# ScalarE's copies, squares and maxima rows of an attention stage cut in two, each half behind another key step, and the first batch's router steps one entry later

## The chip, the cores and the metric

The kernel is one program on one core of a Trainium2 chip. The metric is device time in microseconds (us) of one execution. Five engines work from queues of their own, in order, and wait for each other only by semaphores: TensorE (PE), VectorE (DVE), ScalarE (ACT), GpSimd (POOL) and SyncE (SP, which only issues DMAs).

## What is computed

A graph of 1354 nodes with 128 features goes through four pairs of layers, each with a layer norm ahead and a residual around it. Only the third pair's second half matters here: causal attention with four query heads on two key/value heads of width 32, and behind it a mixture of eight experts of which each node takes two. Cut from the reference:

```python
q = (h @ wq.T).reshape(Bx, Tx, NH, HD).transpose(0, 2, 1, 3)      # NH 4, HD 32; k, v with 2 heads
scores = jnp.einsum('bhtd,bhsd->bhts', q, k) / jnp.sqrt(jnp.float32(HD))
scores = jnp.where(causal[None, None], scores, jnp.float32(-1e+30))
att = jax.nn.softmax(scores, axis=-1)
y = jnp.einsum('bhts,bhsd->bhtd', att, v).transpose(0, 2, 1, 3).reshape(Bx, Tx, Cx)
x = x + y @ wo.T
flat = _rmsnorm(x, ln2_w).reshape(-1, Cx)
probs = jax.nn.softmax(flat @ router_w.T, axis=-1)
tp, ti = jax.lax.top_k(probs, TOPK)                                # TOPK 2 of 8 experts
```

## The kernel before

The nodes lie in 11 tiles of 128, in three batches (`GROUPS`): tiles 0 to 3 and 4 to 7 (512 nodes each) and tiles 8 to 10 (330 nodes). Attention goes batch by batch over the queries. In batch g, for each key/value head v and each key tile kt up to the batch's last, there is a key step for each of the two query heads: TensorE makes the scores with the keys on the partitions (L1018, and L1021 for the causal mask), ScalarE takes the exponential (L1358), and TensorE multiplies by the values beside a block of ones (`values`, L832), so that one bank holds the head's output and its sum of exponentials. The text numbers the steps: step 1.7 is the eighth key step of batch 1. Batch 0 has 16 steps (0.0 to 0.15), batch 1 has 32, batch 2 has 44. The values product of two steps follows one pair of steps later. Scores have two banks and their exponentials four buffers.

The softmax takes each query's maximum off first. The maxima of batch g+1 are made while batch g runs: TensorE makes scores with the queries on the partitions into banks 0 to 2 (L968, L970) and VectorE reduces them (L2041, `mxc`); a product waits until the reduction three before it is done. When all are there VectorE forms their negatives ("minus", L2054 to L2059), TensorE turns these into rows ("rows", L998 for batch 0, L1003 for the others, into bank 7 for batches 0 and 1 and bank 0 for batch 2), and ScalarE copies one row block for each of the four heads beside the queries (L1349). `s_mrow` counts such groups of copies; the first key step of the batch waits for it (L1009).

When a pair of heads is done, ScalarE copies its outputs (L1324) and its sums (L1326) out of the bank (`copy_pair`), four copies of 32 partitions; for two pairs in `sums_on_vector` VectorE copies the sums (L1867). `divide` on VectorE takes the reciprocal of all sums of a batch (L1857) and multiplies (L1858); its place in VectorE's queue is behind the first maximum of the second tile, that of step 1.3, for batch 0, and behind step 2.1 for batch 1. It waits for all copies of the batch (`s_yl`).

Every engine walks the same list `schedule` and does what is its own. The table `early` puts the later steps of a finished batch behind a pair of key steps of the next one: the entry (1, 3) stands behind step 1.7, (g, m) behind step g.(2m+1). The kinds: "normed" (normed rows, VectorE), "out" (output projection `project_out` L841 on TensorE, its sum on VectorE L2002), "squares" (ScalarE, four tiles with their sums of squares, L1223; GpSimd's roots `rms` follow), "token rows" (VectorE), "turn" (TensorE transposes, L853), "split" (ScalarE L1236, VectorE L1707), "route" (router product, L861 and L862), "shift" (logits less their maximum, VectorE L1905 to L1908), "exp" (ScalarE L1287), "choose" 0, 1 and 2 (first expert, L1914 to L1755; second, L1759 to L1755; marks, L1931 to L1943), "rank" (L872, L876), "place" (L1950 to L1957), after which GpSimd sends the rows out to the experts' slots (L1546). "low weights" and GpSimd's L1610 prepare expert weights beside this. The list `tail` follows, with the third batch's same steps and the first expert blocks.

A copy or exponential on ScalarE holds up everything behind it in its queue, and the same is true of VectorE. The functions that the diff touches:

## Time and profile before

| | |
|---|---|
| Timed executions | 768.34, 768.40, 768.85 us (median 768.4) |
| Profiled execution | 765.77 us, its span 763.8 us |
| TensorE busy, granted clock over the span | 635.1 us, 0.944 |
| VectorE, ScalarE, GpSimd busy | 504.7, 376.7, 332.8 us |
| Attention key steps | about 351 to 469 us of the span |

The profile is one execution. A row of a timeline gives start and length in microseconds, engine, line of the kernel, operation, what is written and read, how many instructions were merged, and in brackets the engine's idle time before it and what ended it. A granted clock of 1.00 is 2.4 GHz for TensorE, 0.50 is 1.2 GHz.

### The profile page before, as it was taken

To read this page: it belongs to the slowest core of one execution; us is meant where nothing else is said; L and a number is where in the kernel's file an instruction comes from. 1 tells how busy PE (TensorE), PEld (TensorE's weight loads), DVE (VectorE), ACT (ScalarE), POOL (GpSimd) and SP (SyncE) were. 2 spreads that over 40 slices of the span, in tenths; PEclk is the share of its full clock that TensorE was granted. 3 is DMA by queue.
4 is the path that set the end of the run, shared out by engine and by line. 5 is a ranking of instruction groups with operands and counts; after the bars stand their busy time and mean duration, and the time that the engine had idled before them with its cause. 6 is when DMAs were issued, how large, how long until landed. Compare 5 with 4: busy or idle time off the path is not lost.

```text
span 763.8 us, 12803 instructions
## 1 busy us (share of the span) xinstructions
PE 635.1 (83%) x3534; PEld 489.1 (64%) x3534; DVE 504.7 (66%) x2017; ACT 376.7 (49%) x834; POOL 332.8 (44%) x391
## 2 busy tenths in 40 slices
PE   7893777777777779889879799889969899898997
PEld 6682655555555558676545455779848678676775
DVE  5917899999999994765578665645451655734454
ACT  4404677777776751534555544544311346203564
POOL 2205999999999980352080404354420100210000
PEclk9997899999999999976999978999989899997999
DMA  8966700000000000000140133422172000000011
GB/s 330 355 261 231 263 0 0 0 0 0 0 0 0 0 2 0 14 0 1 38 129 20 47 92 130 145 75 58 39 305 99 4 15 29 18 0 8 21 31 44
DMA packets 25716, 53.49 MB, mean 70 GB/s; under 512 B 5050, under 2 KB 22028, under 8 KB 25036
## 3 DMA queue, kind: packets, MB, share of 16 engines
q1 hardware_dynamic: 24044, 49.62, 18.5%
q0 software_dynamic: 1632, 3.37, 1.3%
q8 instruction: 21, 0.34, 0.2%
q14 instruction: 19, 0.16, 0.1%
HBM read 40.99 MB, written 19.96 MB: 80 GB/s over the span
## 4 chain that ended last, share of the span: by engine, by line
PE 50%; POOL 17%; DVE 13%; issue 11%; ACT 4%; DMA 4%; POOLq 0%; SPq 0%; DVEq 0%; ACTq 0%
POOL rss L1528 13%; POOL work L1523 4%; PE bank L1121 4%; PE bank L1115 4%; PE bank L701 4%; PE bank L832 4%; PE bank L697 3%; PE bank L698 3%; PE bank L968 3%; PE bank L1018 2%; PE bank L929 2%; DMA work<-in_adj_t 2%; PE bank L759 2%; PE bank L760 2%; PE bank L761 2%
## 5 line engine op out<-in xcount | busy, mean ns | idle before, releaser
L732 PE MATMUL bank<-ident,work 128*128 128x128 f32 x330 | 63.7, 298 | 67.2 <-ACT work L1198 64.6
L1523 POOL TENSOR_TENSOR work<-work 128x384 f32<-128x384 f32 x120 | 111.9, 933 | 5.9 <-ACT work L1194 2.4
L726 PE MATMUL bank<-f_m,work 128*128 128x128 f32 x660 | 103.2, 291 | 0.0
L1528 POOL TENSOR_TENSOR rss<-mv,power 128x3 f32<-128x3 f32 x120 | 98.8, 823 | 1.1 <-DVE mv L2302 1.1
L2290 DVE SCALAR_TENSOR_TENSOR work<-bank,rss,f_b 128x128 f32<-128x128 f32 x330 | 94.4, 339 | 5.5 <-POOL rss L1528 4.5
L732 PEld LDWEIGHTS bank<-ident,work 128*128 128x128 f32 x330 | 34.8, 143 | 90.0 <-ACT work L1198 77.6
L726 PEld LDWEIGHTS bank<-f_m,work 128*128 128x128 f32 x660 | 84.3, 194 | 11.5 <-ACT work L1202 7.0
L1194 ACT ACTIVATE work<-work 128x384 f32<-128x384 f32 x120 | 59.5, 496 | 64.9 <-DVE work L2290 58.2
L1421 ACT ACTIVATE work<-bank,pcol 128x512 f32<-128x512 f32 (+1 forms) x84 | 59.5, 725 | 32.1 <-PE bank L761 24.0
L2297 DVE BATCH_NORM_STATS2 stats<-work 128x6 f32<-128x128 f32 x330 | 74.5, 279 | 0.0
L1771 DVE SCALAR_TENSOR_TENSOR x<-bank,wcol,x 128x128 f32<-128x128 f32 x154 | 43.5, 343 | 31.4 <-PE bank L1121 31.3
L2041 DVE TENSOR_REDUCE mxc<-bank 128x1 f32<-128x512 f32 (+4 forms) x84 | 44.1, 567 | 29.5 <-PE bank L968 18.6
L1198 ACT ACTIVATE work<-work 128x384 f32<-128x384 f32 x120 | 57.6, 480 | 0.9 <-POOL work L1523 0.9
L1358 ACT ACTIVATE work<-bank 128x330 f32<-128x330 f32 (+6 forms) x92 | 38.4, 453 | 38.6 <-PE bank L1021 21.6
L1202 ACT ACTIVATE work<-bank 128x384 f32<-128x384 f32 x120 | 53.4, 445 | 0.2 <-PE bank L732 0.2
L1121 PEld LDWEIGHTS bank<-w_both,work 128*128 128x128 f32 x308 | 40.8, 191 | 15.1 <-issue 11.5
L1552 POOL DMA_INDIRECT planes_store<-work x29 | 28.8, 993 | 40.3 <-ACT work L1314 38.8
L2302 DVE BATCH_NORM_AGGREGATE mv<-stats 128x2 f32<-128x9 f32 x330 | 38.0, 168 | 12.4
L1546 POOL DMA_INDIRECT slots_store<-token_rows,place_u x22 | 21.8, 991 | 49.5 <-DVE place_u L1957 43.7
L832 PE MATMUL bank<-work 128*64 128x330 f32 (+6 forms) x184 | 40.5, 519 | 2.7 <-ACT work L1358 2.7
L611 PE MATMUL bank<-adj_hi,ident_r 128*128 128x512 f32 x125 | 33.5, 410 | 9.8 <-DVE mv L1654 6.6
L1121 PE MATMUL bank<-w_both,work 128*128 128x128 f32 x308 | 41.1, 275 | 0.0
(346 smaller groups left out, 1403.4 us busy)
## 6 DMA issues: line engine op xcount, KB each, us to landing
adj_lo_store<-adj_lo SPq DMA_DIRECT2D x1, 7744.0 KB, 21.5
slots_store<-in_slots SPq DMA_DIRECT2D x1, 7735.0 KB, 27.6
work<-in_adj_t SPq DMA_DIRECT2D x10, 704.0 KB, 9.2
adj_lo<-adj_lo_store SPq DMA_DIRECT2D x2, 2816.0 KB, 15.8
w_both<-in_moe_w SPq DMA_DIRECT2D x16, 171.0 KB, 2.4
work<-in_moe_w SPq DMA_DIRECT2D x16, 171.0 KB, 2.4
adj_lo<-adj_lo_store SPq DMA_DIRECT2D x3, 704.0 KB, 6.0
work<-slots_store SPq DMA_DIRECT2D x29, 65.0 KB, 1.8
```

What stands on the lines that cost most here:

```text
L726: last = mm(tile(PS[NF + g], n), tile(R[2], t), f0_m[:], start=True, stop=True)
L732: last = nc.tensor.transpose(tile(PS[g], n), tile(R[0], t), ident[:])
L832: mm(PS[5 + pair % 2][2 * HD * j:2 * HD * (j + 1), o:NODES[g]], VA[:, kt, v, :], PT[(n + j) % 4][:, 0:NODES[g] - o], start=kt == 0, stop=k ...
L1121: last = mm(tile(PS[4 + third.parity], t % 4), tile(HB[third.parity][1], t % 4), w2[third.slot][:, 2 * P:3 * P], start=True, stop=True)
L1194: nc.scalar.activation(R[1][:, c], R[0][:, c], ACT.Tanh, scale=1 / GAIN).then_inc(s_t, 1)
L1198: nc.scalar.activation(R[0][:, c], R[0][:, c], ACT.Silu, scale=1 / GAIN).then_inc(s_h2, 1)
L1202: nc.scalar.activation(R[2][:, FCOLS[g]], PS[g][:, 0:P * len(FG[g])], ACT.Copy).then_inc(s_ht, 1)
L1421: nc.scalar.activation(HB[u.parity][layer - 1][:, 0:w], PS[2 * (layer - 1) + u.parity][:, 0:w], ACT.Relu, scale=pcol[u.slot][:, 2 * layer ...
L1523: nc.gpsimd.tensor_tensor(R[0][:, c], R[0][:, c], R[1][:, c], ALU.add).then_inc(s_h1, 1)
L1528: nc.gpsimd.tensor_tensor(rss[:, c], mv[:, c, 1], power[:, c], ALU.pow).then_inc(s_hr, 1)
L2290: ins = nc.vector.scalar_tensor_tensor(tile(R[0], t), tile(PS[NF + g], m), rss[:, t:t + 1], f0_b[:], ALU.mult, ALU.add)
L2297: ins = nc.vector.bn_stats(stats[:, t, 0:6], tile(R[0], t))
```

## The change

Three kinds of ScalarE work that stood in one block are cut in two and put behind different key steps. `copy_pair` takes one head of the pair (j) at a time: the first behind the step where all stood, the second one key tile later. `squares` takes two tiles at a time: the second half stands in an entry of its own, one entry later. The maxima rows of batches 1 and 2 are copied for heads 0 and 1 at the old place and for heads 2 and 3 behind the second key step of their own batch ("late rows"); `s_mrow` now counts two for each batch, and the key steps of heads 0 and 2 wait for their own half. `project_out` of batch 0 gets a wait for the fourth count, since it writes the bank from which the late rows are read. In `early`, batch 0's steps from "out" to "exp" move one entry later, and "choose" 0 comes into the same entry as "choose" 1; "choose" 2, "rank" and "place" stay. Batch 1's steps stay, but for the second half of its squares. No instruction is added or removed but for the waits.

```diff
--- before.py
+++ after.py
@@ -447,10 +447,10 @@
 
 
         early = {(1, 0): [("normed", 0)], (1, 1): [("normed", 1)], (1, 2): [("normed", 2)],
-                 (1, 3): [("out", 0), ("squares", 0)], (1, 5): [("token rows", 0)], (1, 6): [("turn", 0)], (1, 7): [("split", 0)], (1, 8): [("route", 0)],
-                 (1, 9): [("shift", 0), ("exp", 0)], (1, 10): [("choose", 0, 0)], (1, 11): [("choose", 0, 1)], (1, 12): [("choose", 0, 2)],
-                 (1, 13): [("rank", 0)], (1, 14): [("place", 0)],
-                 (2, 0): [("sums", 1), ("divide", 1)], (2, 3): [("out", 1), ("squares", 1)], (2, 5): [("token rows", 1)],
+                 (1, 4): [("out", 0), ("squares", 0, 0)], (1, 5): [("squares", 0, 1)], (1, 6): [("token rows", 0)], (1, 7): [("turn", 0)],
+                 (1, 8): [("split", 0)], (1, 9): [("route", 0)], (1, 10): [("shift", 0), ("exp", 0)], (1, 11): [("choose", 0, 0), ("choose", 0, 1)],
+                 (1, 12): [("choose", 0, 2)], (1, 13): [("rank", 0)], (1, 14): [("place", 0)],
+                 (2, 0): [("sums", 1), ("divide", 1)], (2, 3): [("out", 1), ("squares", 1, 0)], (2, 4): [("squares", 1, 1)], (2, 5): [("token rows", 1)],
                  (2, 7): [("turn", 1), ("split", 1)], (2, 9): [("route", 1), ("shift", 1), ("exp", 1)],
                  (2, 10): [("choose", 1, 0), ("choose", 1, 1)], (2, 11): [("choose", 1, 2)],
                  (2, 13): [("rank", 1), ("place", 1)], (2, 14): [("total", 1)], (2, 15): [("table", 0)], (2, 16): [("sums", 2)]}
@@ -475,8 +475,8 @@
             room = len(steps) - 5
             for n, (h, step) in enumerate(steps):
                 schedule.append(("key", g, h, step))
-                if g == 0 and n == 1:
-                    schedule.append(("rows", 0, 1, None))
+                if n == 1:
+                    schedule.append(("rows", 0, 1, None) if g == 0 else ("late rows", g, 1, None))
                 if g == 0:
                     schedule += [("stack", 0, 0, m) for m in stack_at.get(n, ())]
                 take = len(ahead) if n == room - 1 else len(ahead) // max(room - n, 1)
@@ -835,6 +835,8 @@
             def project_out(g):
 
                 pe.wait_ge(s_y, g + 1)
+                if g == 0:
+                    pe.wait_ge(s_mrow, 4)
                 if g == 1:
                     pe.wait_ge(s_mxr, sum(kind == "max" for kind, *_ in schedule))
                 for t in GROUPS[g]:
...
@@ -1006,11 +1008,11 @@
                     kt, o = item
                     if kt == 0 and h == 0:
                         pe.wait_ge(s_rope, 2 * NG)
-                        pe.wait_ge(s_mrow, g + 2 if g > 0 else 1)
+                        pe.wait_ge(s_mrow, 2 * g + 1)
                         pe.wait_ge(s_vc, NG)
                         pe.wait_ge(s_pads, 2 + KV_HEADS)
-                    if g == 0 and kt == 0 and h == 2:
-                        pe.wait_ge(s_mrow, 2)
+                    if kt == 0 and h == 2:
+                        pe.wait_ge(s_mrow, 2 * g + 2)
                     if n_key >= 2:
                         pe.wait_ge(s_e, n_key - 1)
                     dst = PS[3 + n_key % 2]
@@ -1216,12 +1218,13 @@
                 act.wait_ge(s_pre, g + 1)
                 nc.scalar.activation(R[2][:, COLS[g]], R[2][:, COLS[g]], ACT.Tanh).then_inc(s_tanh1, 1)
 
-            def squares(g, ready, dump):
+            def squares(g, ready, dump, half):
 
                 act.wait_ge(ready, g + 1)
-                for t in GROUPS[g]:
+                for t in GROUPS[g][2 * half:2 * half + 2]:
                     ins = nc.scalar.activation(dump(t), tile(xn, t), ACT.Square, accum_out=ssq[:, t:t + 1])
-                ins.then_inc(s_sq3, 1)
+                if half == 1:
+                    ins.then_inc(s_sq3, 1)
 
             def tile_squares(j):
                 t = GROUPS[-1][j]
@@ -1313,18 +1316,17 @@
                     act.wait_ge(s_back[b % YRING], 16 * (b // YRING))
                 nc.scalar.activation(YB[b % YRING], tile(PS[6], b % 2), ACT.Copy, scale=BLK[:, b % RING, P + 1:P + 2]).then_inc(s_yc, 1)
 
-            def copy_pair(g, v):
+            def copy_pair(g, v, j):
                 act.wait_ge(s_pv, keys_before(g, v + 1))
                 if v == 0 and g > 0:
                     act.wait_ge(s_y, g)
                 bank = PS[5 + (g * KV_HEADS + v) % 2]
-                for j in range(2):
-                    h = 2 * v + j
-                    at = 2 * HD * j
-                    ins = nc.scalar.activation(YT[HD * h:HD * (h + 1), NCOLS[g]], bank[at:at + HD, 0:NODES[g]], ACT.Copy)
-                    if (g, v) not in sums_on_vector:
-                        ins = nc.scalar.activation(RL[HD * h:HD * (h + 1), 0:NODES[g]], bank[at + HD:at + 2 * HD, 0:NODES[g]], ACT.Copy)
-                    ins.then_inc(s_yl, 1)
+                h = 2 * v + j
+                at = 2 * HD * j
+                ins = nc.scalar.activation(YT[HD * h:HD * (h + 1), NCOLS[g]], bank[at:at + HD, 0:NODES[g]], ACT.Copy)
+                if (g, v) not in sums_on_vector:
+                    ins = nc.scalar.activation(RL[HD * h:HD * (h + 1), 0:NODES[g]], bank[at + HD:at + 2 * HD, 0:NODES[g]], ACT.Copy)
+                ins.then_inc(s_yl, 1)
 
             for kind, g, h, item in schedule:
                 if kind == "stack":
@@ -1338,15 +1340,17 @@
                 elif kind == "pair":
                     finished = (g, h)
                 elif kind == "squares":
-                    squares(g, s_x2, row_dump)
+                    squares(g, s_x2, row_dump, h)
                 elif kind == "split":
                     group_hi(1, g)
                 elif kind == "exp":
                     route_exp(g)
-                elif kind == "rows":
+                elif kind in ("rows", "late rows"):
                     act.wait_ge(s_mt, g + 2 if g > 0 else h + 1)
-                    for hh in range(HEADS) if g > 0 else range(2 * h, 2 * h + 2):
-                        ins = nc.scalar.activation(QS[hh][g][96:128, 0:NODES[g]], PS[ROW_BANK[g]][HD * (hh - 2 * h):HD * (hh - 2 * h + 1), 0:NODES[g]], ACT.Copy)
+                    for j in range(2):
+                        hh = 2 * h + j
+                        row = HD * (hh if g > 0 else j)
+                        ins = nc.scalar.activation(QS[hh][g][96:128, 0:NODES[g]], PS[ROW_BANK[g]][row:row + HD, 0:NODES[g]], ACT.Copy)
                     ins.then_inc(s_mrow, 1)
                 elif kind == "key":
                     kt, o = item
@@ -1358,9 +1362,11 @@
                     nc.scalar.activation(PT[n_key % 4][:, 0:NODES[g] - o], PS[3 + n_key % 2][:, 0:NODES[g] - o], ACT.Exp,
                                          scale=float(HD) ** -0.5).then_inc(s_e, 1)
                     n_key += 1
-                    if finished and h % 2 == 1 and kt == (0 if finished in sums_on_vector else 1):
-                        copy_pair(*finished)
-                        finished = None
+                    first_copy = 0 if finished in sums_on_vector else 1
+                    if finished and h % 2 == 1 and first_copy <= kt <= first_copy + 1:
+                        copy_pair(*finished, kt - first_copy)
+                        if kt > first_copy:
+                            finished = None
 
             def last_copies():
                 act.wait_ge(s_pv, keys_before(NG - 1, KV_HEADS))
```

## Rows read from the trace of the kernel before

**Rows 1.** The page, part 4: shares by engine of the chain that ended last.

```profile
PE 50%; POOL 17%; DVE 13%; issue 11%; ACT 4%; DMA 4%; POOLq 0%; SPq 0%; DVEq 0%; ACTq 0%
```

**Rows 2.** The chain of waits, 390 to 540 us: start us, us, what.

```profile
388.31 3.36 DVE work L1857
...
394.94 1.71 PE bank L841 x8
```

**Rows 3.** ScalarE's timeline, first hand-over; columns as told above.

```profile
373.82 0.57 ACT L1324 ACTIVATE work<-bank 32x512 f32<-32x512 f32 x1
...
379.77 2.38 ACT L1349 ACTIVATE adj_lo<-bank 32x512 fp32r<-32x512 f32 x4 [1.73 <-PE bank L1003]
...
383.58 2.27 ACT L1358 ACTIVATE work<-bank 128x512 f32<-128x512 f32 x4 [0.95 <-PE bank L1018]
...
385.88 0.58 ACT L1324 ACTIVATE work<-bank 32x512 f32<-32x512 f32 x1
...
397.85 0.31 ACT L1223 ACTIVATE token_rows<-xn 128x128 f32<-128x128 f32 x1 [7.28 <-DVE xn L2002]
```

**Rows 4.** TensorE's timeline, first hand-over.

```profile
376.77 0.36 PE L792 MATMUL bank<-adj_lo 128*96 128x330 f32 x1 [1.71 <-issue]
...
394.42 0.52 PE L968 MATMUL bank<-adj_lo 96*128 96x512 f32 x1 [3.48 <-DVE mxc L2041]
```

**Rows 5.** VectorE's timeline, second half of batch 1.

```profile
411.86 0.18 DVE L1905 COPY lg<-bank 128x32 f32<-128x32 f32 x1
...
412.63 2.29 DVE L2041 TENSOR_REDUCE mxc<-bank 128x1 f32<-128x512 f32 x4
...
414.84 0.17 DVE L1914 TENSOR_REDUCE rt<-probs 128x4 f32<-128x32 f32 x1
...
416.60 1.89 DVE L2041 TENSOR_REDUCE mxc<-bank 128x1 f32<-128x330 f32 x4
...
424.10 0.19 DVE L2054 TENSOR_REDUCE m_neg<-mxc 128x12 f32<-128x36 f32 x1
```

**Rows 6.** TensorE's timeline, second half of batch 1.

```profile
407.46 0.28 PE L861 MATMUL bank<-a_rboth,split_hi 128*128 128x16 f32 x1
...
408.37 0.48 PE L1018 MATMUL bank<-adj_lo 128*128 128x512 f32 x1
...
413.09 0.77 PE L968 MATMUL bank<-adj_lo 96*128 96x512 f32 x2
```

**Rows 7.** ScalarE's timeline, second hand-over.

```profile
426.00 1.78 ACT L1349 ACTIVATE adj_lo<-bank 32x330 fp32r<-32x330 f32 x4 [0.84 <-PE bank L1003]
...
429.12 0.79 ACT L1358 ACTIVATE work<-bank 128x330 f32<-128x330 f32 x2 [0.87 <-PE bank L1018]
...
429.93 1.20 ACT L1324 ACTIVATE work<-bank 32x512 f32<-32x512 f32 x2
...
437.21 0.31 ACT L1223 ACTIVATE token_rows<-xn 128x128 f32<-128x128 f32 x1 [2.93 <-DVE xn L2002]
...
438.30 0.18 ACT L1223 ACTIVATION_READ_ACCUMULATOR token_rows<-xn 128x1 f32 x1
```

**Rows 8.** VectorE's, then TensorE's timeline, second hand-over.

```profile
431.16 3.35 DVE L1857 RECIPROCAL work<-work 128x512 f32<-128x512 f32 x1 [0.99 <-ACT work L1324]
...
435.29 1.16 PE L841 MATMUL bank<-a_wo,work 128*128 128x128 f32 x8 [0.98 <-DVE work L1858]
```

**Rows 9.** TensorE's timeline, batch 2: pairs of key steps.

```profile
440.26 0.57 PE L1018 MATMUL bank<-adj_lo 128*128 128x330 f32 x2
...
441.46 0.57 PE L1018 MATMUL bank<-adj_lo 128*128 128x330 f32 x2
...
449.50 0.98 PE L1018 MATMUL bank<-adj_lo 128*128 128x330 f32 x2 [0.38 <-ACT work L1358]
...
451.71 0.92 PE L1018 MATMUL bank<-adj_lo 128*128 128x330 f32 x2
```

**Rows 10.** Busy times by stretch: length, PE, PEld, DVE, ACT, POOL, granted clock, DMA.

```profile
449.26:452.67 3.41, 3.17 (x10) 1.48 (x12) 2.93 (x18) 2.33 (x7) 0.00 (x0) 0.52 0.01 2
```

More of the change, by code:

```diff
@@ L986, in _ @@
                     total_counts(g)
-                elif kind in ("sums", "divide", "squares", "token rows", "split", "shift", "exp", "choose", "place", "table", "low weights", "high q", "high k", "normed"):
+                elif kind in ("sums", "divide", "squares", "token rows", "split", "shift", "exp", "choose", "place", "table", "low weights", "high q", "high k", "normed", "late rows"):
                     continue
@@ L2093, in later_layers @@
                         up_lo(g)
-                    elif kind in ("key", "stack", "rows", "value", "high q", "high k", "squares", "turn", "route", "rank", "total", "exp"):
+                    elif kind in ("key", "stack", "rows", "late rows", "value", "high q", "high k", "squares", "turn", "route", "rank", "total", "exp"):
                         continue
```

## The prediction

> **What bounds the kernel now.** I read the page first. The chain that ended last is half TensorE, then GpSimd and VectorE [rows 1]; but the diff touches only the attention stage, roughly 345 to 470 us, so the whole-span shares say little and I went on to the chain there. In the first hand-over between batches it runs through VectorE's 3.36 us reciprocal and, six microseconds on, the output projection [rows 2]. ScalarE's timeline around it shows blocks of four copies, 2.4 us each, ahead of the exponentials that TensorE needs [rows 3]. TensorE's timeline shows two holes: 1.71 us while the first block runs, and 3.48 us that ends with a maximum reduced by VectorE [rows 4]. So ScalarE is late before the divide, and VectorE's divide is what ends last. I then read VectorE and TensorE through batch 1's second half [rows 5, 6], the second hand-over [rows 7, 8], and the clock [rows 9, 10].
>
> **First hand-over: 2.4 us gained, and given back at the divide.** The first head pair's copies go to key steps 0.11 and 0.13 instead of all to 0.11. TensorE's hole of 1.71 us [rows 4] waits for a stack copy queued behind all four, so it shrinks by two copies, 1.2 us (the block runs from 373.82, each about 0.59 us) [rows 3]. The other two fall into ScalarE's idle 1.73 us ahead of the maxima rows [rows 3], which hides them; without that hole they would cost 1.2 us. Of the four rows copies (2.38 us at 379.77) two now come before batch 1 begins, another 1.2 us less. So step 1.0, whose exponential starts at 383.58 [rows 3], starts 2.4 us earlier, at about 381.2.
>
> Then the work comes back. Before, four exponentials (2.3 us, 383.58 to 385.85) and four copies (385.88 on) stood ahead of the reciprocal at 388.31 [rows 2, 3]. Now six exponentials (the second copy half follows step 1.5), two rows copies and four pair copies do: 6 x 0.57 + 6 x 0.59 = 7.0 us, and 381.2 + 7.0 = 388.2. The reciprocal starts when it did. VectorE's queue holds the maxima of steps 1.4 onward behind it, and only three banks take maxima, so TensorE again stops at step 1.7's maximum until 394.42: its hole grows from 3.48 to about 5.7 us. The gain is what the divide gains: between 0 and 0.5 us (0.5 if the clock's fall near 377.6 goes with the smaller hole). I take 0.3.
>
> The output projection moves from step 1.7 to 1.9. ScalarE's 7.28 us wait for its sum [rows 3] cost TensorE nothing, since TensorE worked without a gap from 394.42 on; so that move is worth nothing, with the two keys between as cover. The added wait for four rows copies guards bank 7; these are done ten microseconds earlier and it never ends last. The squares' halves are 0.6 us each, beside TensorE's values products: nothing. GpSimd's roots and the token rows come a step later; next behind them is the turn, which also moved. SyncE's weight loads, which wait for the last stack, start 1.2 us sooner and are needed only in batch 2.
>
> **Second half of batch 1: about 1.0 us lost.** Here VectorE is the bound: it runs without idle from 411.86 until it forms the maxima's negatives at 424.10 [rows 5]. Everything the first batch still needs is moved one step later in its queue. The router product (0.91 us, 407.46 to 408.37) moves from in front of step 1.18 to behind 1.19, and the logit shift (0.77 us, 411.86 to 412.63) from behind 1.19 to behind 1.21 [rows 5, 6]. Where the shift stood, it filled time in which TensorE was at the values product: step 1.21's first maximum starts only at 413.09 and ends near 413.6 [rows 6]. With the shift gone from there, VectorE is through with step 1.20 by about 412.8 and waits for that maximum, which is near 413.8 because the router product did not all fit into earlier slack. Two reductions of 0.6 us end at 415.1, then the shift's 0.77 brings it to 415.9, where before the first selection began at 414.84 [rows 5]: 1.05 us late. From there to 424.10 VectorE has the same work. The two selections now stand together, 1.76 (414.84 to 416.60, eight operations, 0.22 each) plus six more at 0.22, 3.1 us in one block; TensorE has three banks, one values product (1.0 us) and the keys to do meanwhile, 3.2 us by their durations, so I cost the block itself at nothing; uncovered it would cost up to the second selection's 1.3 us. Bounds for this part: 0.5 us (TensorE's maximum comes at 413.4) and 2.6 us (shift, first selection and the hole, all exposed); I take 1.0, nearest to the row at 413.09. With the 0.3 gained: 0.7 us late.
>
> **Second hand-over: 0.9 gained, 1.7 lost, 0.6 regained.** The rows copies (four, 1.78 us at 426.00) are halved: 0.9 us less before step 2.0 [rows 7], which is then 0.2 us early. But the divide waits for both pair copies. Before, these two (1.20 us at 429.93) followed step 2.1's exponential and the reciprocal began at 431.16 [rows 7, 8]. Now one copy (0.6), two rows copies (0.9), two exponentials (0.79, as at 429.12) and the other copy (0.6) stand there: 2.9 against 1.2, so 1.7 later, less 0.2: 1.5 us. The projection did not move from step 2.7, where TensorE already waited 0.98 us for the quotient [rows 8], so the whole 1.5 us is exposed. Queued behind it are step 2.8's keys and all after. Then only half of the squares (eight rows from 437.21 to 438.48, about 1.2 us in all) stand ahead of step 2.8's exponential [rows 7]: 0.6 us back. Behind this, TensorE is the bound and carries the delay, about 0.9 us, to the tail; GpSimd's sends and the block loads that start the experts wait for the same chain.
>
> **Sum.** -0.3 + 1.0 - 0.9 + 1.7 - 0.6 = +0.9 us. The profiled execution took 765.77 us (span 763.8 and 2.0 around it), so 766.7; the median of the timed runs is 2.6 us above it, and the same shift there gives 769.3 us. Terms from their bounds: -0.5 + 0.5 - 0.9 + 1.4 - 0.6 = -0.1 up to 0 + 2.6 - 0.9 + 1.8 - 0.6 = +2.9.
>
> **The clock.** From 449.3 on TensorE's granted clock is 0.5 (1.2 GHz) although the engine is busy [rows 10]; a pair of key steps takes 2.21 us (449.50 to 451.71) against 1.20 (440.26 to 441.46) at 2.4 GHz [rows 9]. Five pairs and one rank product lie in it: about 5 us. Ahead of it stood the last short keys of heads 0 and 1 and the router product, thin work at full clock. A shift of a microsecond changes what stands where. The Trainium skill ("TensorE: Matmul & The Clock Gate", Part 1) says the slower clock is the default that activity lifts, and that the monitor is not started by the kernel; by that rule this stretch could go or move between executions with no change in the kernel. The two clock levels agree with the rows; the second half no trace here shows.
>
> **Rivals.**
> (a) Forecast: the gain dies at the divide, small loss later. 768.3 to 769.9 us, chance 0.42.
> (b) The half-clock stretch goes: about -5 + 0.9 = -4.1, 764.3 us. For it: nothing in TensorE's idle time explains the fall, so it is marginal. Against: the stretch is long. Chance 0.17.
> (c) The early gain survives, because VectorE's late work is all covered (term two 0) and the reciprocal starts half a microsecond sooner, and the second divide finds its copies done: -0.5 - 0.9 - 0.6 = -2.0, 766.4 us. Against it: TensorE's recorded wait of 0.98 us. Chance 0.13.
> (d) Slower, by VectorE's block of selections behind step 1.23: if the hole ahead of it is over 1.0 us, TensorE runs out of banks and both shift and first selection come on top, -0.3 + 2.6 - 0.9 + 1.7 - 0.6 = +2.5, 770.9 us. It decides from the point where step 1.25's second maximum waits for a bank longer than VectorE needs for the two it holds. Chance 0.28.
> That the change does not do what it says is no rival: step 1.0's wait is for 2g+1, two copies, and the other two stand behind step 1.1 in ScalarE's queue.
>
> **How the numbers follow.** Most likely (a): 769.3. The range must reach (b) and (d): 763.8 to 771.3. About 0.2% (1.5 us) is what a measurement of this kernel can tell from no change. Faster by more: (b) and (c), 0.30. Slower by more: (d) but for a hundredth that falls just inside, 0.27. Within: (a) and that, 0.43.
>
> **What would show it.** After: TensorE's hole near 376 shrinks to 0.5 us and that before 394 grows past 5; the first reciprocal starts within 0.5 us of 388.3; VectorE idles about a microsecond before step 1.21's maximum; the negatives come 0.7 us late; the second reciprocal starts 1.5 us late and TensorE waits over 2 us before its output projection. Wrong if the first reciprocal moves by a microsecond, or if the clock's stretch after 449 has another length.

## The result, and the profile after

The changed kernel took 775.54 us (median of 4 executions, 773.25 to 779.50), beside 768.37 for the kernel before on the same chip (4 executions, 765.76 to 768.85): a ratio of 1.0092, 95% interval 1.0060 to 1.0124. It is 7.2 us slower, where 769.3 was forecast and the range ended at 771.3. The profiled execution took 776.94 us (before 765.77), its span 775.0 (763.8), at a mean granted clock of 0.931 (0.944).

The page, part 4, shares of the chain that ended last, as [rows 1]: DMA has risen from 4 to 6%, TensorE fallen from 50 to 47%.

```profile
PE 47%; POOL 18%; DVE 13%; issue 12%; DMA 6%; ACT 3%; POOLq 0%; SPq 0%; DVEq 0%; ACTq 0%
```

I then laid the two timelines side by side. 1.2 us of the difference is there at the start, in work that the change does not touch. TensorE's timeline, the same product before, then after:

```profile
21.13 0.47 PE L627 MATMUL bank<-adj_hi,ones_r 128*128 128x512 f32 x1 [0.21 <-ACT adj_hi L1164]
```
```profile
22.36 0.47 PE L627 MATMUL bank<-adj_hi,ones_r 128*128 128x512 f32 x1 [0.21 <-ACT adj_hi L1166]
```

So I measure from batch 1's negatives on VectorE, the last event ahead of the first hand-over: 374.19 in the kernel before, 375.43 after. "From the first negatives" below means less that time.

**First hand-over, after** (TensorE as [rows 4]; ScalarE as [rows 3]; VectorE's reciprocal as [rows 2]):

```profile
376.80 0.36 PE L792 MATMUL bank<-adj_lo 128*96 128x330 f32 x1 [0.50 <-issue]
...
395.05 0.79 PE L970 MATMUL bank<-adj_lo 96*128 96x512 f32 x1 [5.87 <-DVE mxc L2047]
```
```profile
381.90 1.09 ACT L1362 ACTIVATE work<-bank 128x512 f32<-128x512 f32 x2 [0.95 <-PE bank L1020]
...
387.65 0.59 ACT L1326 ACTIVATE work<-bank 32x512 f32<-32x512 f32 x1
388.25 0.59 ACT L1328 ACTIVATE work<-bank 32x512 f32<-32x512 f32 x1
```
```profile
388.87 3.35 DVE L1863 RECIPROCAL work<-work 128x512 f32<-128x512 f32 x1 [2.92 <-ACT work L1328]
```

Step 1.0's exponentials start 1.7 us sooner on the span's clock, the reciprocal 0.6 later (0.68 sooner from the first negatives), the hole behind it is 5.87 us instead of 3.48. That is the forecast.

**Second half of batch 1, after** (VectorE, as [rows 5]; then TensorE, as [rows 6]):

```profile
414.45 1.29 DVE L2047 TENSOR_REDUCE mxc<-bank 128x1 f32<-128x512 f32 x2 [0.88 <-PE bank L970]
418.22 0.18 DVE L1920 TENSOR_REDUCE rt<-probs 128x4 f32<-128x32 f32 x1
...
421.34 2.22 DVE L2047 TENSOR_REDUCE mxc<-bank 128x1 f32<-128x512 f32 x4
...
425.70 0.19 DVE L2060 TENSOR_REDUCE m_neg<-mxc 128x12 f32<-128x36 f32 x1
```
```profile
417.84 0.82 PE L970 MATMUL bank<-adj_lo 96*128 96x512 f32 x2
...
418.89 1.08 PE L832 MATMUL bank<-work 128*64 128x512 f32 x4
419.90 0.39 PE L970 MATMUL bank<-adj_lo 96*128 96x256 f32 x1
420.12 0.22 PE L972 MATMUL bank<-mask,ident_r 128*128 128x128 f32 x1
422.09 0.50 PE L970 MATMUL bank<-adj_lo 96*128 96x512 f32 x1 [1.74 <-DVE mxc L2047]
422.43 0.34 PE L1020 MATMUL bank<-adj_lo 128*128 128x384 f32 x1
...
427.86 0.56 PE L1020 MATMUL bank<-adj_lo 128*128 128x256 f32 x1
```

VectorE runs both selections in one block, 418.22 to 421.31. TensorE has filled its banks by 420.34 and stands for 1.74 us, at the second maximum of step 1.25; the kernel before has no such hole. The keys that followed at 420.82 and 424.04 before come at 422.43 and 427.86: 1.6 us late behind the hole, 3.8 us five microseconds on (1.2 of each is the difference from the start). What lies between is the clock (busy times by stretch, columns as [rows 10]):

```profile
420.00:423.00 3.00, 1.26 (x6) 0.87 (x6) 2.79 (x10) 0.14 (x1) 0.00 (x0) 1.00 0.00 0
423.00:426.40 3.40, 3.40 (x11) 1.55 (x10) 3.15 (x14) 0.84 (x2) 0.00 (x0) 0.50 0.00 0
426.40:429.80 3.40, 3.40 (x16) 2.67 (x16) 0.94 (x6) 0.77 (x2) 0.00 (x0) 0.50 0.00 0
429.80:433.20 3.40, 3.40 (x17) 2.31 (x15) 0.00 (x0) 1.32 (x4) 2.57 (x3) 0.50 0.10 34
...
436.60:446.80 10.20, 9.52 (x30) 5.03 (x32) 7.71 (x9) 4.74 (x18) 3.07 (x4) 0.50 0.21 64
```

Just behind the hole the granted clock falls to 0.50 (1.2 GHz) for 10.2 us, and again from 436.6 for 10.2. In its trace the kernel before is at 1.00 throughout 420 to 449.

**Second hand-over, after** (VectorE, then TensorE, as [rows 8, 9]):

```profile
437.57 3.35 DVE L1863 RECIPROCAL work<-work 128x512 f32<-128x512 f32 x1 [2.67 <-ACT work L1326]
```
```profile
437.55 1.37 PE L832 MATMUL bank<-work 128*64 128x330 f32 x4
...
441.71 2.08 PE L843 MATMUL bank<-a_wo,work 128*128 128x128 f32 x8 [0.64 <-DVE work L1864]
```

The reciprocal is 6.4 us late (431.16 before), 5.2 from the first negatives, where 1.5 was forecast. A values product takes 1.37 us instead of 0.78.

**The tail.** TensorE makes most of it up, since the 13.7 us at half clock from 449.4 on [rows 10] are reduced to 3.4 us (457.1 to 460.5): ScalarE ends the attention's exponentials at 471.8, against 468.9. GpSimd's sends don't: they hang on batch 1's hand-over. SyncE, and GpSimd's last send, of the kernel before, then of after:

```profile
469.36 0.33 SPq L556 DMA_DIRECT2D work<-in_moe_w  x1
470.79 6.97 SPq L552 DMA_DIRECT2D work<-slots_store  x7
```
```profile
466.52 0.96 POOL L1546 DMA_INDIRECT slots_store<-token_rows,place_u  x1 [0.30 <-issue]
```
```profile
472.22 0.33 SPq L556 DMA_DIRECT2D work<-in_moe_w  x1
480.52 4.77 SPq L552 DMA_DIRECT2D work<-slots_store  x5
```
```profile
472.38 0.96 POOL L1552 DMA_INDIRECT slots_store<-token_rows,place_u  x1 [0.30 <-issue]
```

The first block load (L552) may start when all sends have landed. Before, it goes out 3.3 us behind the end of the last send (467.48). After, it goes out 7.2 us behind it (473.34). What is different: the experts' down weights, one DMA of 1536 KB (L556), are issued when the last key step is done, and that is now ahead of the end of the last send. The two kernels also wait for different things. SyncE's last wait before its load, by the view of its waits (what waits, for what, us in total, times, longest), before and after:

```profile
SPq L556 <- PE bank L832: 4.8, 1, 4.8
```
```profile
SPq L549 <- DMA slots_store<-token_rows,place_u: 6.9, 1, 6.9
```

Before, it waits for the last key step alone, and the load follows the down weights by 1.4 us; the sends have landed by then. After, it waits for the sends. TensorE begins the first block with transposes (L894). After the change it waits 3.2 us for that load, and its granted clock is at 0.50 from 481.0 to 487.8; the kernel before shows neither:

```profile
482.32 0.47 PE L894 MATMUL bank<-ident,work 128*128 128x128 f32 x1 [3.24 <-DMA work<-slots_store]
```

Counted on the first block load: 1.2 us from the start, 4.6 because the sends end late, 3.9 because they land late, 9.7 in all; about 1.5 more come in the later layers, which make the 11.2 us between the two spans. (The medians are 7.2 apart.)

### The profile page after: what moved, and what is told of

Its sections match the earlier page's. It is cut to its first block, busy times and chain, and to the rows that moved or that the text cites. A ratio compares the mean times of both kernels' runs of the same rounds, so it can differ in the third digit from the quotient of the medians.

```text
span 775.0 us, 12807 instructions
## 1 busy us (share of the span) xinstructions
PE 640.6 (83%) x3534; PEld 492.4 (64%) x3534; DVE 505.0 (65%) x2017; ACT 376.3 (49%) x834; POOL 332.3 (43%) x391
## 4 chain that ended last, share of the span: by engine, by line
PE 47%; POOL 18%; DVE 13%; issue 12%; DMA 6%; ACT 3%; POOLq 0%; SPq 0%; DVEq 0%; ACTq 0%
POOL rss L1534 12%; POOL work L1529 4%; PE bank L1123 4%; PE bank L1117 4%; PE bank L701 3%; PE bank L832 3%; PE bank L697 3%; PE bank L970 3%; PE bank L698 3%; DMA work<-in_adj_t 2%; PE bank L759 2%; PE bank L931 2%; PE bank L1020 2%; PE bank L760 2%; PE bank L761 2%
## 5 line engine op out<-in xcount | busy, mean ns | idle before, releaser
L970 PE MATMUL bank<-adj_lo 96*128 96x512 f32 (+4 forms) x84 | 34.4, 455 | 11.2 <-DVE mxc L2047 7.6
L832 PE MATMUL bank<-work 128*64 128x330 f32 (+6 forms) x184 | 42.4, 545 | 1.4 <-ACT work L1362 1.4
```

Source lines behind the costliest of these rows:

```text
L832: mm(PS[5 + pair % 2][2 * HD * j:2 * HD * (j + 1), o:NODES[g]], VA[:, kt, v, :], PT[(n + j) % 4][:, 0:NODES[g] - o], start=kt == 0, stop=k ...
L970: last = mm(dst[:, 0:width], QS[h][g][0:96, (t - 4 * g) * P:(t - 4 * g + 1) * P], KS[h // 2][0:96, k0:k0 + width], start=True, stop=c < g)
```

## The experiments

My theory after the traces: the cuts in ScalarE's work cost nothing; the moved entries of batch 0 do, by two things, the half clock behind the hole of 1.74 us, and the collision of the down weights with the sends. The rivals: the cuts' late divides cost it; the moved entries cost it by their lateness alone; the clock falls by chance. Ratios are to the kernel before on the same chip, with 95% intervals; its medians there were 769.99, 768.65, 769.81 and 769.67 us in the four groups of runs.

### Which half of the change: the cuts or the table

The changed kernel with batch 0's entries as before (`e1_old_table`):

```diff
-                 (1, 4): [("out", 0), ("squares", 0, 0)], (1, 5): [("squares", 0, 1)], (1, 6): [("token rows", 0)], (1, 7): [("turn", 0)],
-                 (1, 8): [("split", 0)], (1, 9): [("route", 0)], (1, 10): [("shift", 0), ("exp", 0)], (1, 11): [("choose", 0, 0), ("choose", 0, 1)],
-                 (1, 12): [("choose", 0, 2)], (1, 13): [("rank", 0)], (1, 14): [("place", 0)],
+                 (1, 3): [("out", 0), ("squares", 0, 0)], (1, 4): [("squares", 0, 1)], (1, 5): [("token rows", 0)], (1, 6): [("turn", 0)], (1, 7): [("split", 0)], (1, 8): [("route", 0)],
+                 (1, 9): [("shift", 0), ("exp", 0)], (1, 10): [("choose", 0, 0)], (1, 11): [("choose", 0, 1)], (1, 12): [("choose", 0, 2)],
+                 (1, 13): [("rank", 0)], (1, 14): [("place", 0)],
```

> The changed kernel with batch 0's router steps back at their old entries (the projection behind step 1.7, the two selections apart at 1.21 and 1.23); all copies, squares and maxima rows stay cut in two. Theory A (the moved steps do the harm: the two selections in one block open a hole of 1.74 us on TensorE at 420 us, after which its clock is at 0.5 for 20 of the next 24 us): 767 to 770 us, and no hole over 1 us between 415 and 425. Theory B (the cut copies do it, by the second reciprocal that starts later): 773 to 776 us, as the changed kernel.

769.75 us, ratio 1.0000 [0.9977, 1.0022], as theory A says. The cuts alone are worth nothing that these runs can tell.

The kernel before with the moved entries and nothing cut (`e2_table_only`):

```diff
-                 (1, 3): [("out", 0), ("squares", 0)], (1, 5): [("token rows", 0)], (1, 6): [("turn", 0)], (1, 7): [("split", 0)], (1, 8): [("route", 0)],
-                 (1, 9): [("shift", 0), ("exp", 0)], (1, 10): [("choose", 0, 0)], (1, 11): [("choose", 0, 1)], (1, 12): [("choose", 0, 2)],
+                 (1, 4): [("out", 0), ("squares", 0)], (1, 6): [("token rows", 0)], (1, 7): [("turn", 0)],
+                 (1, 8): [("split", 0)], (1, 9): [("route", 0)], (1, 10): [("shift", 0), ("exp", 0)], (1, 11): [("choose", 0, 0), ("choose", 0, 1)],
+                 (1, 12): [("choose", 0, 2)],
```

> The kernel before with only the moved entries of batch 0, nothing cut in two. Theory A: 773 to 777 us, with the hole near 420 us. Theory B: 767 to 770 us.

775.01 us, 1.0078 [1.0050, 1.0106]. A loss of nearly the same size is here, though not made up alike: the same hole (TensorE's timeline), 17.1 us at half clock from 427.9 on, and no meeting of the down weights with the sends (table below):

```profile
426.23 0.50 PE L968 MATMUL bank<-adj_lo 96*128 96x512 f32 x1 [1.74 <-DVE mxc L2041]
```

The kernel before with only the two selections put in one entry (`e5_paired_only`):

```diff
-                 (1, 9): [("shift", 0), ("exp", 0)], (1, 10): [("choose", 0, 0)], (1, 11): [("choose", 0, 1)], (1, 12): [("choose", 0, 2)],
+                 (1, 9): [("shift", 0), ("exp", 0)], (1, 11): [("choose", 0, 0), ("choose", 0, 1)], (1, 12): [("choose", 0, 2)],
```

> The kernel before with one edit: the first batch's first selection goes from behind step 1.21 to 1.23, into one block with the second. Theory A1 (the block alone does the harm: hole of 1.7 us near 420, then the clock at 0.5): 773 to 776 against 770 of the kernel before on this chip, and the hole in the trace. Theory A2 (the later projection, router product and shift do it together with the block): under 771.5, the hole under 1 us.

771.51 us, 1.0037 [1.0006, 1.0067]. Pairing alone opens the hole, as theory A1 says, but costs some 2.8 us, less than it says:

```profile
423.98 0.50 PE L968 MATMUL bank<-adj_lo 96*128 96x512 f32 x1 [1.74 <-DVE mxc L2041]
```

The changed kernel with the three selection steps in entries of their own, each a step later (`e6_apart`):

```diff
-                 (1, 8): [("split", 0)], (1, 9): [("route", 0)], (1, 10): [("shift", 0), ("exp", 0)], (1, 11): [("choose", 0, 0), ("choose", 0, 1)],
-                 (1, 12): [("choose", 0, 2)], (1, 13): [("rank", 0)], (1, 14): [("place", 0)],
+                 (1, 8): [("split", 0)], (1, 9): [("route", 0)], (1, 10): [("shift", 0), ("exp", 0)], (1, 11): [("choose", 0, 0)],
+                 (1, 12): [("choose", 0, 1)], (1, 13): [("choose", 0, 2)], (1, 14): [("rank", 0), ("place", 0)],
```

> The changed kernel with the selections apart again, each a step later than before (1.23, 1.25, marks at 1.27, rank product and places at 1.29). Theory A1: no hole over 1 us, clock at 1.0 from 415 to 433, 769 to 771. Theory A2: it stays at 773 to 776, since the work is as late as in the changed kernel.

771.88 us, 1.0028 [1.0001, 1.0055], between the two theories. The wait at that maximum is 0.39 us, and the clock stays at 1.00 until 438.8:

```profile
422.79 0.50 PE L970 MATMUL bank<-adj_lo 96*128 96x512 f32 x1 [0.39 <-DVE mxc L2047]
```

### The hole filled, the order kept

If the hole costs by the clock and not by its own length, then filling it with useless work must bring the time back although everything stays as late. The fill is 14 products of 212 columns into a bank that nobody reads then (`e7_fill`):

```diff
+                    if (g, h, t, c) == (2, 3, 10, 0):
+                        for _ in range(14):
+                            mm(PS[7][:, 300:512], ident_r[:], adj_hi[:, 0, 0:212], start=True, stop=True)
```

> The changed kernel with 14 matmuls of 212 columns whose product nobody reads, in front of the maximum that waits for VectorE 1.74 us behind the block (step 1.25, second maximum). If the clock's fall after the hole is what costs: the clock stays at 1.0 from 420 to 433 and the time falls by 3 to 5 us, to about 771. If the hole's own length and VectorE's lateness cost: no change, 774 to 776.

772.71 us, 1.0036 [1.0007, 1.0065], from 1.0092. TensorE's timeline, then the busy times (same columns):

```profile
420.51 1.76 PE L965 MATMUL bank<-adj_hi,ident_r 128*128 128x212 f32 x14
422.41 0.50 PE L973 MATMUL bank<-adj_lo 96*128 96x512 f32 x1
```
```profile
420.00:423.00 3.00, 2.86 (x21) 2.36 (x19) 2.73 (x11) 0.00 (x0) 0.00 (x0) 1.00 0.00 0
423.00:426.40 3.40, 3.40 (x23) 2.30 (x21) 3.19 (x13) 0.98 (x2) 0.00 (x0) 1.00 0.00 0
```

The maximum behind it starts no sooner (422.41 against 422.09), but the clock does not fall. The second reciprocal follows the second negatives by 7.89 us, against 11.87 in the changed kernel: 4.0 us is what the half clock costs there. Yet the whole gained only 4.3 us of 7.2, and the profile says why: attention now ends at 467.1, the down weights go out at 467.50, the last send ends at 468.61, and the first block load goes out at 475.76, 7.1 us behind it. The collision was still there.

A trace is one execution, but the mean granted clock is known for every timed one. It averages 0.930 in the changed kernel, 0.930 with its DMA moved (`e3_after_down_late`, below), 0.931 in `e5_paired_only` and 0.926 in `e2_table_only`, all with the hole, against 0.935 to 0.937 in the kernel before, 0.937 in `e1_old_table`, and 0.934 with the hole filled. That agrees with the clock as the price. But `e6_apart`, whose trace has no such hole, is at 0.931 too, so that its ten executions lost clock by something that its one trace does not tell. And no run has the fill in a kernel without the hole, so what useless work at this place is worth by itself is not known.

### The collision

The down weights behind the first seven block loads, in the changed kernel (`e3_after_down_late`) and in the kernel before (`e4_before_down_late`):

```diff
-            sp.dma_start(DOWN, d["moe_w2"]).then_inc(s_down, 16)
             sp.wait_ge(s_sent, 16 * TOP_K * EARLY)
             sp.wait_ge(s_table, 1)
             for b in range(EARLY_LOADS):
                 load_block(b)
+            sp.dma_start(DOWN, d["moe_w2"]).then_inc(s_down, 16)
```

> The changed kernel, with SyncE's load of the experts' down weights behind the first seven block loads instead of ahead of its wait for the rows sent to the slots. Theory C (this load, issued at 472.2 while GpSimd's last two sends are still to be issued, delays their landing, so that the first block's load starts at 480.5, 7.2 us behind the last send instead of 3.3): the load starts 3 to 3.5 us behind the last send and the time is 4 to 5 us lower than the changed kernel's, about 771 us. If the sends are slow for another reason: no change, 775 us.

772.97 us, 1.0057 [1.0021, 1.0093], from 1.0092. The last send ends at 473.55, and SyncE's first load follows it by 2.6 us:

```profile
476.19 6.95 SPq L552 DMA_DIRECT2D work<-slots_store  x7
```

The gap is a little shorter than theory C said; the gain, 2.6 us by the medians, is not the 4 to 5 expected, and this interval and the changed kernel's overlap, so that this run alone does not show it.

> The same move of the down weights' load in the kernel before, where the last send (467.5) is over before the load is issued (469.4). Theory C: within 1 us of the kernel before, since there was nothing to collide with. If the load's place costs by itself (down weights too late for the first block): slower by some of its 4 to 5 us.

769.55 us, 0.9987 [0.9967, 1.0008]: the move itself is worth nothing where the two don't meet.

Both repairs in one kernel (`f1_fill_down_late`), the selections apart with the DMA late (`f2_apart_down_late`):

> The changed kernel with both repairs: the fourteen fill products ahead of the waiting maximum, and the down weights' DMA issued behind the first seven block loads. Each alone gave back 0.35% (down weights, from 1.0092 to 1.0057) and 0.56% (fill, to 1.0036), and the kernel with the fill alone still showed the first block load 7.1 us behind the last send. Theory (two causes, the hole with its half clock and the collision of DMAs, and nothing else of size): the two add, ratio 0.998 to 1.001, some 768 us, first block load about 3 us behind the last send. Rival 1 (the moved entries cost a third thing, which the changed kernel without both still carries): ratio stays at 1.003 or more. Rival 2 (the collision only hides other waiting, so its removal is worth nothing once the clock is repaired): ratio as with the fill alone, 1.0036.

767.34 us, 0.9967 [0.9947, 0.9988]. Rival 1 is out: with the hole filled and the DMA late the changed kernel is 1.25% faster than as it stands, and not slower than with the old entries (1.0000). The ratio is even below the theory's range, and under 1. As useless products may bring more than they repair (above), that does not show the moved entries' lateness to cost nothing; it leaves no cost that outweighs them. The sum of the two single repairs was 0.9%, within their intervals.

> The changed kernel with the three selection steps in entries of their own (no 3.1 us block on VectorE), and the down weights' DMA behind the seven block loads. With the selections apart alone the ratio was 1.0028 and the first block load came 7.3 us behind the last send. Theory (that remainder is the collision): 0.998 to 1.000, about 767.5 us. Rival (the remainder is a later hand-over and tail): 1.002 to 1.003, as without the DMA's move.

770.24 us, 1.0013 [0.9986, 1.0040]: between theory and rival, and it decides nothing. The load follows the last send by 2.5 us, but its profile has 3.4 us at half clock from 427.9 and 10.2 from 434.7, although no hole as long as a microsecond stands between 397 and 430. So a hole is not the only thing ahead of which the clock falls. Nor is it the kernel alone that decides: up to SyncE's move after 465 this is the program of `e6_apart`, whose trace is at 1.00 from 427.9 to 431.3. In the same way `e4_before_down_late` is the kernel before up to 469, but at 0.50 for 3.4 us from 435.0 and again from 445.2, and `f1_fill_down_late` has 13.6 us at 0.50 from 451.6, where `e7_fill`, the same up to there, is at 1.00.

### What the cuts should have brought

The changed kernel's cuts left the divide waiting for two more steps. Here only the first pair is copied in halves, the others whole, and the maxima rows' second half stands behind step 7 (`e8_late_rows`, with the old entries); `f4_whole_pairs` is the same with that half behind step 1, as in the change.

```diff
-                if n == 1:
+                if n == (1 if g == 0 else 7):
                     schedule.append(("rows", 0, 1, None) if g == 0 else ("late rows", g, 1, None))
...
-                        if kt > first_copy:
+                        if finished != (0, 0) and kt == first_copy:
+                            copy_pair(*finished, 1)
+                            finished = None
+                        elif kt > first_copy:
                             finished = None
```

> A version that should beat both: old entries for the first batch, first pair's copies in two, the other pairs' copies whole, maxima rows in two with the second half behind step 7 of the batch, that is behind the copies that the divide waits for, squares in two. If the first reciprocal is what ends last in each hand-over, it starts 2 us sooner in the first and 0.9 in the second: 765 to 767 against 770. If the clock takes it back: 768 to 771.

765.74 us, 0.9945 [0.9919, 0.9971]: 0.55% better than the kernel before and than `e1_old_table`, some 4 us (the medians are 2.9 and 4.0 apart).

> As the version that beat the kernel before, but the second half of the maxima rows stands behind step 1 of its batch, as in the changed kernel; so it differs from the changed kernel with the old entries (ratio 1.0000) only in that all pairs but the first are copied whole. Theory (what ate the gain is that the second halves of the last pairs' copies gate both divides): 0.994 to 0.997, first reciprocal about 386.7 to 387.5 and the second about 430. Rival (the rows' second half behind step 1 ate it, as two copies of it stand ahead of the steps that the divide follows): 0.999 to 1.000, first reciprocal near 388.

770.12 us, 1.0006 [0.9981, 1.0030]: the rival's number, but the theory's mechanism. Both reciprocals are as early as the theory says, 387.19 and 429.98:

```profile
387.19 3.35 DVE L1866 RECIPROCAL work<-work 128x512 f32<-128x512 f32 x1 [2.05 <-ACT work L1328]
...
423.81 0.19 DVE L2063 TENSOR_REDUCE m_neg<-mxc 128x12 f32<-128x36 f32 x1
...
429.98 3.35 DVE L1866 RECIPROCAL work<-work 128x512 f32<-128x512 f32 x1 [1.00 <-ACT work L1326]
```

The attention even ends at 464.3, 4.7 us ahead of the kernel before, whose 13.7 us at half clock from 449.4 shrink to 3.4. But the down weights then go out at 464.67, the last send ends at 465.79, and SyncE waits:

```profile
464.67 0.33 SPq L556 DMA_DIRECT2D work<-in_moe_w  x1
473.01 6.96 SPq L552 DMA_DIRECT2D work<-slots_store  x7
```

Is that the whole reason, and does the DMA hold up the sends or the loads? `g1_pairs_down_late` moves it behind the loads; `g2_down_between` issues it after the wait for the sends, but ahead of the loads:

```diff
-            sp.dma_start(DOWN, d["moe_w2"]).then_inc(s_down, 16)
             sp.wait_ge(s_sent, 16 * TOP_K * EARLY)
             sp.wait_ge(s_table, 1)
+            sp.dma_start(DOWN, d["moe_w2"]).then_inc(s_down, 16)
             for b in range(EARLY_LOADS):
```

> The kernel with whole pair copies (but the first) and the rows' second half behind step 1, with the down weights' DMA behind the seven block loads. Without that move its attention ended 4.6 us sooner than in the kernel before, and its first block load came 7.15 us behind the last send, so that it took 1.0006 of the time before. Theory (the DMA's issue ahead of the last send costs about 4 us whenever attention ends early, and ate the gain): first load 2.5 to 3 us behind the last send, ratio 0.993 to 0.996. Rival (the profiled execution's early end was a matter of the clock in that one execution, and the rows' place costs the time): 0.999 to 1.001 again.

764.72 us, 0.9945 [0.9910, 0.9981]; its span is 761.0. SyncE:

```profile
467.07 6.95 SPq L552 DMA_DIRECT2D work<-slots_store  x7
```

> The same kernel, with the down weights' DMA issued after all sends of the two batches have landed, but still ahead of the first block load. It tells what the DMA collides with. If it holds up the landing of the last sends: the sends land in time, first load within 3.5 us of the last send's end, ratio as with the DMA behind the loads, or up to 0.3% more as the 1536 KB then run beside the block loads. If it held up the block loads and not the sends: the first loads land late instead, their data 4 us later, and the ratio stays near 1.000.

766.72 us, 0.9947 [0.9921, 0.9973]. The first load is 2.9 us behind the last send (465.95), with the DMA ahead of it. The seven loads land in 2.1 us in the median, against 1.9 in `g1_pairs_down_late`, and that costs nothing that shows. So it is the landing of the sends that the DMA holds up. `f3_rows_down_late`, the better kernel with the DMA late:

> The version that beat the kernel before (old entries; only the first pair's copies and the squares cut; rows cut with the second half behind step 7), with the down weights' DMA behind the seven block loads. It showed no collision in its profile (first load 2.9 us behind the last send), so the theory says nothing changes: 0.993 to 0.996. Rival (a smaller part of the collision is always there, or varies between executions): 0.990 to 0.993.

765.74 us, 0.9949 [0.9924, 0.9975], as `e8_late_rows` without it, whose send and DMA don't meet (3.0 us).

In all sixteen traces the sign of the time between the last send's end and the down weights' issue decides:

| kernel | end of last send | down weights issued | first block load behind the send |
|---|---|---|---|
| before | 467.48 | 469.36 | 3.3 |
| `e1_old_table` | 469.16 | 470.88 | 3.2 |
| `e2_table_only` | 477.67 | 479.12 | 2.9 |
| `e5_paired_only` | 473.58 | 475.37 | 3.2 |
| `e8_late_rows` | 466.10 | 467.64 | 3.0 |
| after | 473.34 | 472.22 | 7.2 |
| `e6_apart` | 470.00 | 468.87 | 7.4 |
| `e7_fill` | 468.61 | 467.50 | 7.1 |
| `f4_whole_pairs` | 465.79 | 464.67 | 7.2 |
| seven with the DMA behind the sends | | | 2.5 to 2.9 |

In the first five SyncE waits for the last key step and not for the sends, as told above for the kernel before, and the load follows the down weights by 1.4 us; what a late landing costs is therefore read against the last row, 4.3 to 4.9 us. Which of the two comes first hangs on the half-clock stretch from about 450 on. In the eight traces where it is 13.7 us long TensorE's last values product ends 1.4 to 1.8 us behind the last send's end; in the eight where it is 3.4 us or absent, 1.2 us ahead of it. `f1_fill_down_late` is of the first kind and `e7_fill` of the second, with one program up to there: in part it is chance whether an execution has the collision. In the four that have it TensorE waits 3.2 to 3.5 us for the first block, and 3.4 to 6.8 us at half clock follow; of the twelve others two have 3.4 us there and the rest none. Moving the DMA raised the mean granted clock of the timed executions as well, from 0.934 to 0.941 (`e7_fill`, `f1_fill_down_late`) and from 0.937 to 0.944 (`f4_whole_pairs`, `g1_pairs_down_late`).

In the four cases with the DMA ahead the load goes out 0.8 to 0.9 us after the 1536 KB have landed by the DMA view (7.5 us from 464.67 gives 472.2 in `f4_whole_pairs`), so the sends' completion came with the end of the large transfer. The Trainium skill ("DMA: Bandwidth & Descriptors", Queues, rings and completion order) says that a completion is a strongly ordered write, which lands only behind every earlier write of the same DMA engine, whatever its queue; the landing times agree. They would agree with plain sharing of the engines too, and no run here separates the two.

## Why the prediction was wrong, by its own steps

**First hand-over, -0.3 (0 to -0.5).** Right in mechanism, small in size. From the first negatives the reciprocal starts at 13.44 us instead of 14.12: -0.68, just outside the range; the clock's fall near 377.6 did go with the smaller hole. The hole of 1.71 us shrank to 0.50, that of 3.48 grew to 5.87 (forecast 5.7). What dies at the divide is now measured: 12.34 us with whole pairs (`f4_whole_pairs`), 11.20 with the rows' second half out of the way too (`e8_late_rows`).

**Second half of batch 1, +1.0 (0.5 to 2.6).** This step failed, though its arithmetic on VectorE held. VectorE idles 0.67 and 0.88 us ahead of the maxima around step 1.21 against 0.56 before, the microsecond foretold. The second negatives follow the first by 50.27 us, against 49.91 before and 49.69 with the old entries: 0.4 to 0.6 late, where 0.7 was foretold. What failed is "I cost the block itself at nothing", from three banks, a values product and the keys as 3.2 us of cover "by their durations". At 418.22, when the block begins, TensorE is 0.4 us into two of the maxima that were counted as cover (417.84); its banks are full at 420.34, after 2.1 us and not 3.2. The block is 3.1 us, and with the reduction behind it 3.9 until the waiting maximum starts (422.09). The hole is 1.74.

**Second hand-over, -0.9 + 1.7 - 0.6.** The first two terms are right to the hundredth. From the second negatives to the second reciprocal: 7.06 us before, 6.17 with halved rows and whole pairs (`f4_whole_pairs`: -0.89), 7.87 with the pair copies cut too (`e1_old_table`: +1.70). The third was not measured by itself. In the changed kernel the time from negatives to reciprocal is 11.87; the 3.98 us above `e7_fill` are the clock's. TensorE's wait ahead of the output projection, foretold as over 2 us, is 2.18 in `e1_old_table` but 0.64 in the changed kernel, where TensorE is itself late by the clock. And the sum of the cuts' terms, -0.1, is what `e1_old_table` shows with 1.0000.

**The clock.** I looked for a change of the stretch after 449 and gave it a rival, a gain of 5 us. That stretch is indeed marginal: 13.7 us long in the kernel before and in seven of the others (`e1_old_table` and `e8_late_rows` among them), 3.4 us or nothing in the changed kernel, in `e6_apart`, `e7_fill`, `f4_whole_pairs` and the rest. What I had drawn from the Trainium skill ("TensorE: Matmul & The Clock Gate", Part 1), that the monitor is not started by the kernel, so that the stretch could come or go with no change in it, now has a trace: it is absent in `e7_fill` and 13.6 us long in `f1_fill_down_late`. So the last sign, a stretch of another length, could not tell right from wrong. But I priced rival (d), the hole behind the block, at full clock. It was the case that came, with a larger price: 2.5 us was foretold, and the clock adds 4.0 in the second hand-over alone. Nor did the time come as (d) said, on VectorE: the negatives are 0.4 us late, where (d) has 2.3. Of its two signs one was wrong, VectorE's idle time ahead of the block staying under a microsecond each time; the other came true, step 1.25's second maximum waiting 1.74 us, longer than two reductions of 0.6.

**The tail.** "GpSimd's sends and the block loads that start the experts wait for the same chain" was a sentence without a sum. They are two chains, TensorE's keys (which release the down weights) and batch 1's router (which releases the sends), and in the traces their order turned round, by the first getting its half-clock stretch back and the second being late by the hole's. Moving the DMA gives back 0.35% (2.7 us) of the changed kernel, 0.15% of `e6_apart`, 0.7% of `e7_fill` and 0.6% (4.7 us) of `f4_whole_pairs`; only `e7_fill`'s and `f1_fill_down_late`'s intervals lie apart.

**What stays open.** What starts the half clock where no hole stands ahead of it (from 449.4 before, 427.9 in `f2_apart_down_late`), and why it lasts 3.4 us one time and 17.1 another; one program can show different stretches, so single traces do not decide it. Also whether `e2_table_only` is 0.4% worse than `e5_paired_only` by the later entries or by its longer half clock (17.1 us against 3.4 and 6.8); `f1_fill_down_late` speaks for the clock, but only if the fill brings nothing of its own. A fill in the kernel before, which would tell, was not run.

## What to carry to other kernels

When two short steps are put in one place of an engine's queue, count the banks that the other engine has free at that moment, from the rows, not how many there are; a hole of under two microseconds on TensorE can cost more behind it than in it, so price each new hole at half clock too. Cutting a block of copies helps whoever waits for the first of them and hurts whoever waits for the last: cut only those pairs whose last copy gates nothing. And a gain ahead of a large transfer can be lost to it: issue bulk loads behind the small transfers whose landing starts the next stage.

## What was not expected of the hardware

A hole of 1.74 us on TensorE was followed within 2 us by half clock in all four kernels that had it (10.2 us in the changed one and again with its DMA late, 17.1 in `e2_table_only`, 3.4 in `e5_paired_only`), in the changed one with the engine busy without a gap; 1.76 us of useless products in its place prevented it in both traces that have them. And a 1536 KB load issued 1.1 us before the end of an indirect send of GpSimd put off the load that waits for it from 2.5 to 2.9 us behind the send to 7.1 to 7.4, though the send's own data is small; issued behind the send's landing, not at all.
